# Linear scores issued as the last piece of a slot instead of ahead of its transposes, projections and mixing

### Which function is being tuned?

```python
xn = _ln(x, g1, b1)
attn_out = _swa(xn, Wqkv_a, bqkv_a, Wp_a, bp_a)       # softmax over a band of 128 keys
ssm_out = _linattn(xn, Wqkv_s, bqkv_s, Wo_s, bo_s)    # chunks of 128, carried state
mixed = (attn_out + ssm_out) @ Wo + bo
x1 = x + mixed
mlp = gelu(_ln(x1, gm, bm) @ W1 + b1m) @ W2 + b2m
return x1 + mlp
# in _linattn, for each chunk and head:
A = jnp.einsum('bhce,bhde->bhcd', qi, ki) * tril      # the linear scores
num = einsum('bhce,bhef->bhcf', qi, S) + einsum('bhcd,bhdf->bhcf', A, vi)
```

### What does the change do?

`lin_scores` is called behind the block of the slot that turns maxima, prepares the next sequence, and does `to_tokens`, `to_columns` and `mix`, instead of ahead of it. The next score tile that TensorE makes is the next slot's exponential tile, as before. In which slots it is called, and what it does, stay as they are.

```diff
                     for t in range(NLIN):
                         if s == b * NT + LIN_AT[t] + LAG:
                             lin_out(b, t)
-                for b in range(B):
-                    for t in range(NLIN):
-                        if s == b * NT + LIN_AT[t]:
-                            lin_scores(b, t)
                 if s == V0_AT:
                     pe.wait_ge(w_ready, 2)
                     values(0, 0)
...
                             to_columns(b * N + m)
                     if s == b * NT + MIX_AT:
                         mix(b)
+
+                for b in range(B):
+                    for t in range(NLIN):
+                        if s == b * NT + LIN_AT[t]:
+                            lin_scores(b, t)
                 if s == AMAX_AT + B:
                     turn_amax()
```

### Where does the old version spend its time?

The page is one execution under the profiler, slowest core; times in us unless marked ns, Lnnn a source line. Parts: engine busy times, 40 slices in busy tenths (PEclk is TensorE's granted clock), DMA queues, the critical chain, the costliest instruction groups (busy, mean ns, idle before and its releaser), DMA issues.

```text
span 289.9 us, 8370 instructions
## 1 busy us (share of the span) xinstructions
PE 231.5 (80%) x3207; PEld 156.5 (54%) x3207; DVE 194.1 (67%) x860; ACT 169.8 (59%) x295; POOL 154.1 (53%) x201
## 2 busy tenths in 40 slices
PE   1677679888989968965998798289788959999875
PEld 1434377455656545643764465157556646578644
DVE  5967933387976365798464579987874998855330
ACT  5673253799866768762557677227646748722440
POOL 6050500669698767554676754646847566530350
PEclk9996765599999999995899999759979979999999
DMA  5975460043232025022301512122000040010111
GB/s 165 211 211 141 131 181 1 5 120 103 59 105 67 14 65 160 4 61 68 97 6 44 153 35 60 54 57 60 5 3 6 17 132 2 2 36 2 37 36 36
DMA packets 25407, 19.94 MB, mean 69 GB/s; under 512 B 3340, under 2 KB 25239, under 8 KB 25368
## 3 DMA queue, kind: packets, MB, share of 16 engines
q1 hardware_dynamic: 25344, 19.41, 25.4%
q10 hardware_dynamic: 24, 0.01, 0.0%
HBM read 3.29 MB, written 1.05 MB: 15 GB/s over the span
## 4 chain that ended last, share of the span: by engine, by line
PE 53%; DVE 27%; ACT 11%; issue 7%; DMA 0%; ACTq 0%; DVEq 0%
DVE masked_s L1348 8%; PE acc L473 5%; PE acc L633 5%; PE misc L348 5%; PE sc L613 5%; ACT pe_ring L1021 5%; PE acc L498 4%; PE sc L435 4%; PE acc L488 3%; PE sc L417 3%; PE sc L452 3%; PE misc L374 3%; ACT pl_ring L1028 2%; DVE v L1303 2%; PE misc L507 2%
## 5 line engine op out<-in xcount | busy, mean ns | idle before, releaser
L1348 DVE CUSTOM_DVE_ANT_0 masked_s<-sc,mask_band 128x192 bf16<-128x192 f32 x192 | 56.9, 352 | 29.0 <-PE sc L417 28.5
L1021 ACT ACTIVATE pe_ring<-sc 128x1024 f32<-128x1024 f32 x56 | 57.1, 1020 | 14.2 <-PE sc L435 13.8
L882 POOL TENSOR_SCALAR_AFFINE_SELECT pe_ring<-pe_ring 128x512 f32<-128x512 f32 x48 | 31.3, 652 | 50.2 <-ACT pe_ring L1021 50.2
L1028 ACT ACTIVATE pl_ring<-sc 128x1024 f32<-128x1024 f32 x32 | 32.8, 1025 | 15.1 <-PE sc L452 15.1
L890 POOL TENSOR_SCALAR_AFFINE_SELECT pl_ring<-pl_ring 128x1024 f32<-128x1024 f32 x32 | 35.6, 1111 | 8.3 <-ACT pl_ring L1028 8.1
L473 PE MATMUL acc<-pe_ring,v 128*32 128x128 f32 x896 | 37.8, 289 | 0.0
L884 POOL TENSOR_SCALAR_AFFINE_SELECT pe_ring<-pe_ring 128x512 f32<-128x512 f32 x48 | 32.7, 682 | 0.0
L435 PE MATMUL sc<-stack 64*128 64x128 bf16 x448 | 23.6, 228 | 4.3 <-DVE maxc L1348 3.8
L473 PEld LDWEIGHTS acc<-pe_ring,v 128*32 128x32 f32 x896 | 21.9, 112 | 8.9 <-issue 2.0
L435 PEld LDWEIGHTS sc<-stack 64*128 64x128 bf16 x448 | 13.5, 98 | 20.0 <-issue 15.2
L858 POOL CAST parts<-rest 128x512 bf16<-128x512 f32 x16 | 10.6, 662 | 22.6 <-DVE rest L1262 11.9
(11 more groups left out here) (197 smaller groups left out, 471.9 us busy)
## 6 DMA issues: line engine op xcount, KB each, us to landing
stack<-parts SPq DMA_DIRECT2D x96, 128.0 KB, 2.5
stack<-zeros SPq DMA_DIRECT2D x14, 128.0 KB, 3.8
rest<-L_attn_x SPq DMA_DIRECT2D x4, 256.0 KB, 3.7
out<-phi_q SPq DMA_DIRECT2D x4, 256.0 KB, 2.3
xn_all<-L_attn_x SPq DMA_DIRECT2D x3, 256.0 KB, 4.0
w<-L_attn_W SPq DMA_DIRECT2D x2, 256.0 KB
xn_all<-L_attn_x SPq DMA_DIRECT2D x4, 64.0 KB, 1.9
stack<-ones SPq DMA_DIRECT2D x2, 128.0 KB, 3.7
```

What stands on the lines that cost most here:

```text
L882: pool.affine_select(out=prev, in_=prev, pattern=[[0, 4], [-1, C]], compare_op=ALU.is_gt, fill=0.0, base=0, channel_multiplier=1)
L1021: nc.scalar.activation(dst, src, ACT.Exp).then_inc(sc_free(use), 1)
L1028: nc.scalar.activation(pl_ring[:, lt % RL, :], sc_of(use)[:, :], ACT.Copy).then_inc(sc_free(use), 1)
L1348: ins = nc.vector.tensor_tensor_reduce(out=masked_s[:, g % 2, o:o + w], in0=sc_of(use)[:, o:o + w], in1=mask, scale=1.0, scalar=2 * NEG, o ...
```

### How long did it take before?

| | us |
|---|---|
| median of three runs | 295.37 |
| lowest and highest | 293.79 and 296.25 |
| profiled execution, its own time | 291.72 |
| profiled execution, span | 289.9 |
| TensorE matmuls busy | 231.5 (80% of the span) |
| VectorE busy | 194.1 (67%) |
| ScalarE busy | 169.8 (59%) |
| GpSimd busy | 154.1 (53%) |

### What happened to the run time?

The edit cost 6.2% of the run time.

| | before | after |
|---|---|---|
| median of four executions, us | 294.58 | 312.67 |
| lowest to highest, us | 292.45 to 296.25 | 312.53 to 313.23 |
| profiled span, us | 289.9 | 311.0 |
| mean granted TensorE clock, share of full speed | 0.906 | 0.878 |
| matmuls busy, us | 231.5 | 238.1 |

The kernel became slower by the factor 1.0624, with a 95% interval of 1.0568 to 1.068: 18.1 us. It executes the same 8370 instructions. In the profiled executions, 21.1 us apart, the first exponential tile starts on ScalarE at 50.4 and 52.1 us; from there to the last one 194.5 us became 214.2 us; from the last one to the end it is 45.0 and 44.7 us. Nearly the whole difference lies in the slots that make exponential tiles. Ratios are taken over undisturbed executions, and where a kernel had too few of those, none is given.

A forecast was written before the change was run, and what follows sets the result against it. The prediction took TensorE to bound most of the stretch of slots with linear scores. It counted 18 us of the 26 us of new waits, took off 8.5 us of removed waiting, and forecast 305 us, range 295 to 314.

The forecast's parts named there:

- What goes: In the slots with linear scores: their wait on the exponential, 8.5 us in 19 cases, is filled; up to 8.5 us gained.
- What comes: Maxima's scores wait for ScalarE's copy of the linear tile: some 0.8 us in each of 32 slots, 26 us.
- Two thirds of it count: Of the 26 us of new waits, about 18 us lie on the path; where VectorE holds TensorE up they are absorbed.
- The sum: Whole kernel: 18 us of new waits less 8.5 us removed, about 9.5 us slower, 305 us; slower by over 1%: 0.73.
- The strongest way to the other side: VectorE and ScalarE run ahead, new waits fall where TensorE awaits VectorE anyway: near 291 us; faster by over 1%: 0.10.

### Why was the prediction right in direction, range and mechanism, and sized its terms wrongly?

The main cause of the 18.1 us: with the linear scores made last, only the next exponential's scores stand between them and the next row maxima's scores, which reuse the same PSUM buffer, and ScalarE's 1.02 us copy out of that buffer is laid bare. TensorE waits 20.2 us for it where it waited 1.7 us. With that copy cut to an eighth of its columns from the fourth tile on, and nothing else altered, the changed kernel took 293.8 us, with half of them 304.25 us, with all 312.67 us.

In the profiled executions the stretch from the first exponential's scores to the last grew by 19.3 us. TensorE's wait for the copy grew by 18.5 us, the wait of the linear scores for the exponential fell by 8.3 us, all of its other waits grew by 3.6 us, and matmuls were busy 5.2 us longer at a lower granted clock: 19.0 us together.

- **What goes: the wait of the linear scores for the exponential, 8.5 us, counted as up to 8.5 us of gain.** The wait went (0.2 us is left), the gain mostly did not come. With the copy cut short the changed order took 293.8 us and the unchanged kernel, copy whole, 293.94 us; in these two profiles TensorE's waits for ScalarE fell from 10.8 to 4.9 us and its waits for VectorE rose from 23.5 to 28.8 us. With the copy cut short in both orders the changed one was 3.2 us faster (293.8 against 296.97 us), which by these medians is the most that the removed wait was worth. This is the step that failed: the prediction took a wait off in full, while it discounted the new waits by a third, and TensorE met VectorE's waits instead.
- **What comes: a wait of some 0.8 us in each of 32 slots, 26 us in all.** The mechanism and the size of one were right: up to 0.9 us, and the maxima's scores start 1.51 us after the linear scores where about 1.5 was said. There were 25 waits and not 32, 20.2 us and not 26. Behind the last four linear tiles no maxima's scores follow, since those are made seven slots ahead. Behind three others the exponential's scores had waited 0.64 to 0.97 us for VectorE, and the maxima's scores after them waited for nothing.
- **Two thirds of it count, 18 us** (two thirds of 26 are 17.3). The copy's full cost in the changed order was 18.9 us (312.67 - 293.8), close to the 18 us, and that is in part luck: fewer microseconds of wait than reckoned, more of them in the time, and 5 us of longer busy time in the profile that the sum did not have. The prediction thought that a third would be absorbed where VectorE holds TensorE up; the largest such wait, for the values that VectorE writes, instead grew from 10.8 to 12.8 us, while VectorE itself waited 46.0 us for maxima's scores, 28.5 before.
- **The sum, 9.5 us slower, 305 us.** It came to 18.1 us and 312.67 us, inside the range of 295 to 314 but near its end. By the runs with the short copy, nearly all of the miss of 8.6 us is the 8.5 us taken off in full: 18.9 us of cost had next to nothing to set against them.
- **What was not in the sum: the clock.** In the first sequence's stretch of the profiled execution matmuls were busy 5.3 us longer at a granted clock of 0.79 instead of 0.91. In the kernel before the clock became full at about 58 us and stayed so until 129 us. In the changed one it became full at about 65 us and fell to the lower of its two levels (1.2 and 2.4 GHz) at about 75 and 88 us, for some 3 and 7 us. From 70 to 74 us TensorE had been busy 2.24 us and from 84 to 88 us 1.86 us, with waits for the copy and for VectorE between. The Trainium skill, "TensorE: Matmul & The Clock Gate", section "A second HAM failure mode: psum-queue depth-cycling", tells of short idle gaps between groups of matmuls that go round PSUM banks, with the clock going back and forth between two levels. The trace agrees in that stretch alone; in the two behind it, with the same waits for the copy, the clock was 0.91 in both orders. Executions at mean clocks from 0.874 to 0.896 took the same time within 0.7 us, so it isn't what sets the result; how much of the 18.1 us came by way of it was not measured.
- **The strongest way to the other side, 291 us, with work arriving early at VectorE and ScalarE.** It did not come. Even with the new cost cut away the changed order only reached 293.8 us.

One question stays open: why the unchanged kernel became 1.3% slower, 296.97 us, when ScalarE's copy was cut short. In its profile TensorE's waits are as long as in the kernel before (34.5 and 34.3 us) and matmuls were busy 5.7 us longer at a lower clock, but another execution at nearly the usual clock, 0.902, took 297.63 us. It bears on the 3.2 us, since without it the benefit would look smaller still.

### What carries over to other kernels?

Where several kinds of tiles share a pair of PSUM buffers, work on TensorE between two openings hides the read of the buffer that is opened next: before moving a piece, list for each opening which tile it reuses, who reads that tile, and what work lies between, and do it for all kinds. Here the same transposes and projections hid two reads, and taking them from either cost 13 to 18 us. Do not take a removed wait off in full: here 8.5 us of removed waiting was worth between nothing and 3.2 us, since TensorE then waited for VectorE instead, while new waits of 0.8 us, 25 times over, came out nearly in full.

The Trainium skill, "Perfetto Trace Analysis", section "Optimization Strategy", says that consistent bubbles, the same gap repeating on the engine that should be saturated, can mean that there is not enough PSUM for the next tile. The trace agrees: 25 waits of at most 0.9 us on one line, for one of two buffers, which moved with the length of the read. Here the change of order brought them on, with the number of buffers unchanged, and no run tried a third buffer.

### What did the runs show of the hardware that was not expected?

The release of a buffer is steady: in the slots looked at, ScalarE began its copy 0.44 us after the first of the eight matmuls that filled the buffer, with the clock at full, and the first matmul into the drained buffer began 0.05 to 0.06 us after the copy's end (113.02 to 113.08, and 101.88 to 101.93 with the short copy). Relieving an engine that is no bottleneck did not help and seems to have hurt: with 20 us less work on ScalarE the kernel before took 296.97 us instead of 293.94.
